# Second expert layer of a two-layer model by pairs of experts, with the residual and the gates gathered with the rows

## What was changed

The second expert layer no longer goes by single experts. `choose_pairs` gives each token one of 28 unordered pairs of experts and sorts the 8192 tokens into 91 tiles of 128 slots, each of one pair. `attend_batches` writes `z` into rows of 258 values in DRAM, and `choose_pairs` writes the sum of the two residuals and the two gates behind it in the same row. In each of 91 steps `route_pairs` gathers such rows once, runs both experts of the pair on them, adds gate times output of both and the residual from PSUM and the gathered row, normalises in the tile, and scatters the 128 finished rows to the output with an indirect DMA; empty slots carry an index out of bounds and are left out. `expert_out`, the second gathers and the plain output DMAs are gone from this layer. GpSimd adds the two residuals in `attend_batches`. The first expert layer loses only arguments that it didn't use. In the diff `PAIR_STEPS` is 91 and `ROW` is 258.

```diff
 SLOT_TILES = 2 * NT + 32
+PAIRED = 8
+NPAIR = PAIRED * (PAIRED - 1) // 2
+PAIR_STEPS = (TOK + NPAIR * (P - 1)) // P
+ROW = 2 * D + 2
+NOWHERE = 65536.0
...
-            def gather(q):
-                t, m = q // per_batch, q % per_batch
-                if q % (BPG * per_batch) == 0:
-                    chunks = -(-(t // BPG + 1) * S // CH)
-                    for u in range(2):
-                        pool.wait_ge(rows_out[u], 16 * len(range(u, chunks, 2)))
-                if m == 0 and t >= GOT:
-                    pool.wait_ge(added, t - GOT + 1)
-                nc.gpsimd.indirect_dma_start(got[t % GOT][:, m, :], None, c.expert_out[0:(t // BPG + 1) * S * P, :],
-                                             bass.IndirectOffsetOnAxis(ex.slots[:, q:q + 1], 0)).then_inc(gathered[t % GOT], 16)
...
-            def first_sum(t):
-                dve.wait_ge(gathered[t % GOT], 16 * BLK * TOPK * (t // GOT + 1))
-                wait_past(dve, added, t)
-                for j in range(BLK):
-                    at = BLK * t + j
-                    s = nc.vector.scalar_tensor_tensor(out=sum1[:, j, :], in0=got[t % GOT][:, TOPK * j, :],
-                                                       scalar=ex.gates[:, at, 0:1], in1=c.rows[:, at, :],
-                                                       op0=ALU.mult, op1=ALU.add)
-                s.then_inc(half_added, 1)
-
-            def second_sum(t):
-                dve.wait_ge(half_added, t + 1)
-                wait_past(dve, kept, t - HELD + 1)
-                for j in range(BLK):
-                    s = nc.vector.scalar_tensor_tensor(out=total[:, t % HELD, j, :], in0=got[t % GOT][:, TOPK * j + 1, :],
-                                                       scalar=ex.gates[:, BLK * t + j, 1:2], in1=sum1[:, j, :],
-                                                       op0=ALU.mult, op1=ALU.add)
...
+def in_output_order(rows, m):
+    return rows.rearrange("(s g n) w -> n s g w", n=NPG, s=B)[m]
+def choose_pairs(nc, c, ex, pairs, logit, groups):
...
+        @block.sync
+        def _(sp):
+            sp.wait_ge(vector_did, vec(0, "second_gate"))
+            for k in range(CHUNKS):
+                for m in range(NPG):
+                    sp.dma_start(in_output_order(c.pair_rows, m)[:, k * WIDE:(k + 1) * WIDE, D:],
+                                 groups[m * B:(m + 1) * B, k * WIDE:(k + 1) * WIDE, :]).then_inc(c.gates_out, 16)
...
+            for u in range(CHUNKS):
+                nc.tensor.matmul(rank_bank[u][:, 0:WIDE * NPAIR], every[:, :], chunk(chosen, u), start=True, stop=True
+                                 ).then_inc(counted, 1)
+            for j in range(NT):
+                mm = nc.tensor.matmul(total_bank[:, 0:NPAIR], every[:, :], chosen[:, j, :], start=j == 0, stop=j == NT - 1)
+            mm.then_inc(totalled, 1)
+            for u in range(CHUNKS):
+                pe.wait_ge(copied, u + 1)
+                nc.tensor.matmul(rank_bank[u][:, 0:WIDE * NPAIR], back[:, :], chunk(chosen, u), start=True, stop=True
+                                 ).then_inc(ranked, 1)
+            for k in range(PARTS):
+                pe.wait_ge(lows_done, k + 1)
...
+        def _(dve):
...
+            nc.vector.tensor_tensor(chosen[:, :, :], bcast(pair[:, :], NPAIR), along(pair_f[:, :], NT), ALU.is_equal
+                                    ).then_inc(vector_did, 1)
+            nc.vector.tensor_tensor(top_first[:, :], best[:, 0, :], best[:, 1, :], ALU.is_gt).then_inc(vector_did, 1)
...
+            did("second_part")
+            for k in range(TOPK):
+                nc.vector.tensor_tensor(left[:, k, :], top[:, 1 - k, :], part[:, 1 - k, :], ALU.subtract).then_inc(vector_did, 1)
+                did(("first_left", "second_left")[k])
+                nc.vector.tensor_tensor(groups[:, :, D + k], left[:, k, :], part[:, k, :], ALU.add).then_inc(vector_did, 1)
+            for u in range(CHUNKS):
...
+            nc.vector.tensor_tensor(per_tile[:, 1:, 0], per_tile[:, 1:, 0], pad[:, 0:NPAIR - 1], ALU.add).then_inc(vector_did, 1)
+            did("padded")
+            line = lambda ap: ap.rearrange("p e j -> p (e j)")
+            nc.vector.tensor_tensor_scan(line(scan[:, :, :]), line(ones[:, :, :]), line(per_tile[:, :, :]), 0.0,
+                                         ALU.mult, ALU.add).then_inc(vector_did, 1)
+            nc.vector.tensor_tensor_scan(until[:, :], ones[:, 0, 0:NPAIR], tiles[:, :], 0.0, ALU.mult, ALU.add).then_inc(vector_did, 1)
+            did("scan")
+            for u in range(CHUNKS):
+                dve.wait_ge(ranked, u + 1)
+                s = nc.vector.tensor_tensor(place[:, u * WIDE:(u + 1) * WIDE, :],
+                                            rank_bank[u][:, 0:WIDE * NPAIR].rearrange("p (j e) -> p j e", e=NPAIR),
+                                            scan[:, :, u * WIDE:(u + 1) * WIDE].rearrange("p e j -> p j e"), ALU.add)
+            s.then_inc(vector_did, 1)
+            did("place")
+            nc.vector.tensor_tensor(placed[:, :, :], place[:, :, :], chosen[:, :, :], ALU.mult).then_inc(vector_did, 1)
+            did("placed")
+            nc.vector.tensor_reduce(slot[:, :], placed[:, :, :], AX.X, ALU.add).then_inc(vector_did, 1)
+            did("slot")
...
+def route_pairs(nc, c, ex, pairs, out):
...
+    S, BATCH, RING, DEEP, LEAD, LAG = PAIR_STEPS, 8, 12, 3, 14, 10
...
+        @block.gpsimd
+        def _(pool):
+            pool.wait_ge(c.tokens_out[ex.name], 16 * 4 * NPG)
+            pool.wait_ge(c.gates_out, 16 * 4 * NPG)
+            def gather(s):
+                wait_past(pool, turned, s - FETCHED + 1)
+                wait_past(pool, added, s - FETCHED + 1)
+                nc.gpsimd.indirect_dma_start(rows_sb[:, s % FETCHED, :], None, c.pair_rows,
+                                             bass.IndirectOffsetOnAxis(pairs.take[:, s:s + 1], 0)).then_inc(fetched[s % FETCHED], 16)
+            def scatter(s):
+                pool.wait_ge(kept, s + 1)
+                nc.gpsimd.indirect_dma_start(rows_out, bass.IndirectOffsetOnAxis(pairs.put[:, s:s + 1], 0), total[:, s % HELD, :], None,
+                                             bounds_check=TOK - 1, oob_is_err=False).then_inc(scattered[s % HELD], 16)
+            for s in range(-LEAD, S + LAG):
+                if 0 <= s + LEAD < S:
+                    gather(s + LEAD)
+                if 0 <= s - LAG:
+                    scatter(s - LAG)
+            for u in range(HELD):
+                pool.wait_ge(scattered[u], 16 * len(range(u, S, HELD)))
+        @block.sync
+        def _(sp):
+            for s in range(S):
+                if 2 * s % LOADED == 0:
+                    experts = experts_of(mybir.EngineType.SP, s)
+                for j in range(2):
+                    r = (2 * s + j) % RING
+                    wait_past(sp, hid_ready, s - RING // 2 + 1)
+                    sp.dma_start(w1_now[r][:, :], flat(ex.w1[:, bass.ds(experts[2 * s % LOADED + j], 1), :])).then_inc(w1_in[r], 16)
...
+            def output(s, experts):
+                pe.wait_ge(hid_ready, s + 1)
+                wait_past(pe, added, s - 2)
+                for j in range(2):
+                    for k in range(2):
+                        w = flat(ex.w2[:, bass.ds(experts[j], 1), k * D:(k + 1) * D])
+                        mm = nc.tensor.matmul(y_bank[s % 3][:, j * D:(j + 1) * D], hid[s % DEEP][:, 2 * j + k, :], w,
+                                              start=k == 0, stop=k == 1)
+                mm.then_inc(y_made, 1)
...
+            def activate(s):
+                act.wait_ge(hid_made, s + 1)
+                wait_past(act, y_made, s - DEEP + 1)
+                for j in range(2):
+                    r = (2 * s + j) % RING
+                    for k in range(2):
+                        x = nc.scalar.activation(hid[s % DEEP][:, 2 * j + k, :], hid_bank[s % 3][:, (2 * j + k) * P:(2 * j + k + 1) * P],
+                                                 ACT.Gelu, bias=w1_now[r][:, H2 + k:H2 + k + 1])
+                x.then_inc(hid_ready, 1)
+            def root(k):
+                lo, count = BATCH * k % HELD, ends[k] - BATCH * k
+                act.wait_ge(eps_set, 1)
+                act.wait_ge(moments_done, ends[k])
+                wait_past(act, inverted, k - HELD // BATCH + 1)
+                nc.scalar.activation(std[:, lo:lo + count], moments[:, lo:lo + count, 1], ACT.Sqrt, bias=eps[:, 0:1]).then_inc(rooted, 1)
...
+        @block.vector
+        def _(dve):
+            def add_outputs(s):
+                row, done = s % FETCHED, s % HELD
+                gates = rows_sb[:, row, 2 * D:]
+                dve.wait_ge(y_made, s + 1)
+                dve.wait_ge(fetched[row], 16 * (s // FETCHED + 1))
+                wait_past(dve, added, s)
+                nc.vector.scalar_tensor_tensor(out=sum1[:, :], in0=y_bank[s % 3][:, 0:D], scalar=gates[:, 0:1], in1=rows_sb[:, row, D:2 * D],
```

(162 more changed lines are left out.)

290 lines of the change are left out of this document (209 added, 81 removed).

## The computation

```python
def _L1_ffn_ref(x, ...):                      # S, B, H = 256, 32, 128;  E, K, F = 8, 2, 256
    ...                                       # attention across the batch gives attn
    x1 = x + attn
    hn2 = layernorm(x1, ln2_w, ln2_b).reshape(s * b, h)
    logits = hn2 @ router_w.T
    rp = jax.nn.softmax(logits, axis=-1)
    topw, topi = jax.lax.top_k(rp, K)         # 2 of 8 experts for each token
    gates = jnp.sum(jax.nn.one_hot(topi, E, dtype=hn2.dtype) * topw[..., None], axis=1)
    hmid = jax.nn.gelu(jnp.einsum('th,ehf->tef', hn2, w1), approximate=False)
    y = jnp.einsum('tef,efh->th', hmid * gates[:, :, None], w2)
    return x1 + y.reshape(s, b, h)

x = _layernorm(x + _L1_ffn_ref(x, ...), axis=-1)     # the output
```

## Where the time went without the edit

| what | value |
| --- | --- |
| device time, median of 3 executions without the profiler | 2428.65 us (2428.12 to 2438.82) |
| span of the profiled execution, first to last instruction | 2280.3 us |
| the profiled execution's own device time beside that span | not stated in the page |
| mean granted clock of TensorE over the span | 0.919 of full speed |
| busy: PE, PEld, DVE, ACT, POOL | 1852.0, 1535.4, 1511.6, 1299.4, 1116.1 us |
| first and last row gather of the second expert layer (`route`) | begin at 1921.4 and 2167.8 us |
| row gathers of both expert layers | 296, 946 ns each |
| gathers of expert rows in the second layer | 128, 945 ns each |

### One profiled run, no edit

One profiled execution on the slowest core, in us unless ns is written; L12 is line 12 of the kernel. 1 busy time (PEld: TensorE's weight loads), 2 busy tenths in 40 slices (PEclk: granted clock), 3 DMA queues, 4 the chain that ended last, 5 costly groups with the idle time before them and its releaser, 6 DMA issues. The chain is left out here.

```text
span 2280.3 us, 52688 instructions
## 1 busy us (share of the span) xinstructions
PE 1852.0 (81%) x16756; PEld 1535.4 (67%) x16788; DVE 1511.6 (66%) x6102; ACT 1299.4 (57%) x3101; POOL 1116.1 (49%) x1382
## 2 busy tenths in 40 slices
PE   7799999999999789899948888769999946986510
PEld 6555555555555578899937777658999946975510
DVE  1587787888887658442248999768788847533355
ACT  3688888888888442345537888735455411664310
POOL 2233333333333131666668888424545532777765
PEclk9999999999999899999969999989999965997855
DMA  7899999999999410457721222210000001764443
GB/s 226 297 306 319 313 309 314 311 313 314 313 311 309 153 56 1 146 168 196 195 60 44 60 60 60 45 46 1 20 1 20 20 19 51 209 195 129 125 97 76
DMA packets 198091, 353.94 MB, mean 155 GB/s; under 512 B 25280, under 2 KB 145856, under 8 KB 196800
## 3 DMA queue, kind: packets, MB, share of 16 engines
q1 hardware_dynamic: 140752, 294.77, 39.8%
q0 software_dynamic: 17664, 36.21, 6.9%
q10 hardware_dynamic: 39408, 19.60, 3.0%
HBM read 165.87 MB, written 145.52 MB: 137 GB/s over the span
## 5 line engine op out<-in xcount | busy, mean ns | idle before, releaser
L179 POOL TENSOR_SCALAR_AFFINE_SELECT heads_raw_relative<-heads_raw_relative 128x508 f32<-128x508 f32 x256 | 166.6, 674 | 493.5 <-ACT heads_raw_relative L564 453.2
L1403 POOL DMA_INDIRECT moe_route_rows_sb<-tokens,moe_taken x296 | 280.0, 946 | 174.9 <-POOLq L59 62.0
L1564 DVE COPY moe_route_y<-moe_route_bank 128x128 f32<-128x128 f32 x296 | 86.0, 291 | 282.1 <-PE moe_route_bank L1461 268.1
L564 ACT COPY heads_raw_relative<-heads_rel_bank 128x768 f32<-128x768 f32 x247 | 199.0, 806 | 118.2 <-PE heads_rel_bank L459 117.8
L488 PE MATMUL attend_turn_bank<-ident,attend_score 128*128 128x128 f32 x1536 | 229.2, 285 | 21.9 <-ACT attend_prob_t L570 21.5
L488 PEld LDWEIGHTS attend_turn_bank<-ident,attend_score 128*128 128x128 f32 x1536 | 162.2, 141 | 117.1 <-ACT attend_prob_t L570 69.5
L570 ACT ACTIVATE attend_prob_t<-attend_turn_bank 128x384 f32<-128x384 f32 x512 | 225.2, 501 | 5.9 <-PE attend_turn_bank L488 5.9
L574 ACT ACTIVATE attend_score<-attend_score,attend_extreme 128x128 f32<-128x128 f32 x512 | 215.5, 421 | 9.1 <-DVE attend_extreme L621 8.8
L621 DVE CUSTOM_DVE_ANT_0 attend_score<-attend_score_bank,heads_relative 128x256 f32<-128x256 f32 x512 | 215.4, 421 | 0.0
L1503 ACT COPY moe_route_rows_t<-moe_route_bank 128x128 f32<-128x128 f32 x296 | 78.7, 266 | 210.8 <-PE moe_route_bank L1443 200.7
L1452 PE MATMUL moe_route_bank<-moe_route_rows_t,moe_route_w_now 128*128 128x128 f32 x1184 | 197.1, 292 | 0.4 <-ACT moe_route_rows_t L1503 0.4
(11 more groups left out here) (328 smaller groups left out, 5103.5 us busy)
## 6 DMA issues: line engine op xcount, KB each, us to landing
shear<-heads_raw_relative SPq DMA_DIRECT2D x128, 768.0 KB, 5.4
heads_relative<-shear SPq DMA_DIRECT2D x128, 768.0 KB, 6.6
moe_route_w_now<-moe_w SPq DMA_DIRECT2D x296, 129.0 KB
expert_out<-moe_route_y ACTq DMA_DIRECT2D x73, 256.0 KB
qk_heads<-heads_qk_out SPq DMA_DIRECT2D x32, 256.0 KB, 4.2
heads_qk<-qk_heads SPq DMA_DIRECT2D x128, 64.0 KB
tokens<-moe_z SPq DMA_DIRECT2D x8, 1024.0 KB, 3.9
moe_route_rows_sb<-tokens,moe_taken POOLq DMA_INDIRECT x296
```

The source lines that it names most:

```text
L179: m = nc.gpsimd.affine_select(out=future, in_=future, compare_op=ALU.is_ge, fill=-BIG, base=1 - P, pattern=[[0, QUAD], [1, P - 1]], channe ...
L564: nc.scalar.copy(raw[:, ring, 2 * half:2 * half + 2, :], r_bank[:, :, 0:W]).then_inc(rel_moved, 1)
L1403: nc.gpsimd.indirect_dma_start(rows_sb[:, s % TAKEN, :], None, c.tokens, bass.IndirectOffsetOnAxis(ex.taken[:, s // S, s % S:s % S + 1], 0 ...
```

## Forecast, written ahead of the run

GpSimd's indirect DMAs, one each 1.25 us, were taken to set the pace of most of the second expert layer. Stage 124 us less, choice 8 and residual sums 2 us more: 114 us less, so 2315 us, between 2290 and 2358.

## Measured

The edit saved 4.5% of the run time.

The kernel after takes 2323.05 us (median of 4 executions, 2315.99 to 2328.56) against 2432.44 us before (2428.12 to 2438.82). The ratio is 0.9552, with a 95% interval of 0.9525 to 0.9579: 4.5% faster, 109 us. The prediction was 2315 us, with 2290 to 2358 as its range.

The account below looks back on a forecast made before the run.

Parts of the forecast that it names:

- The price of an indirect DMA: Second expert layer: GpSimd issues one indirect DMA each 1.25 us; the 156 issues remaining after the first scatters take 195 us.
- GpSimd issuing without a pause: Second expert layer: GpSimd issues 16 or 17 indirect DMAs in every 20 us, setting the pace for most of it.
- The length of the stage: From the second expert layer's first row gather to the span's end: from 359 to about 235 us, 124 us less.
- TensorE beside it: Pair steps: TensorE takes 1.90 us at full clock, under GpSimd's 2.5, and 2.4 at clock 0.78; 10 us added for collisions.
- The choice of pairs: Choice before the second expert layer: operations on 1792 values and a scan add about 12 us, dropped steps save 4.
- GpSimd's additional sums in the attention stage: Attention stage: GpSimd's 16 additional sums of residuals mostly hide, costing 2 us.
- The other side: Pair steps: bounds-checked scatter or wide gather costs GpSimd 2.5 us, TensorE at half clock; stage 370 us, kernel 2450 us.
- The sum: Whole kernel: 124 us from the stage, less 8 for the choice and 2 for GpSimd's sums, gives 114 us, so 2315.

## Afterwards

### Why the prediction was right, and where its steps were off

**The main cause.** The change makes the second expert layer issue 182 indirect DMAs on GpSimd instead of 270, and that is where most of the time comes from. The kernel before with 88 of its gathers left out, and its sums fed from the remaining ones, took 2327.9 us, 0.9614 of its own time; the whole change has 0.9552 and 2323.05 us. In the other direction, 91 additional gathers that nobody reads brought the kernel after from 2323 to 2448 us, above the 2432 us of before. With its 91 scatters, the indirect DMAs that write the finished rows, made into plain stores of SyncE it took 2220.91 us. With scatters of half the rows, but as many, it took 2319.3 us: what counts is the number of instructions.

**The price of an indirect DMA: right.** The prediction priced each indirect DMA that falls away at the 1.25 us between GpSimd's issues. The additional gathers cost 1.34 us of the stage each. With 88 gathers fewer in the kernel before, the stage, from the first row gather of the second expert layer to the end, fell from 447.6 to 344.8 us, 1.17 us each. Leaving out half of the matmuls saved only 19 us, so TensorE doesn't set the stage.

**GpSimd issuing without a pause: not so in ordinary executions.** The prediction read from the page's trace that GpSimd issues 16 or 17 DMAs in every stretch of 20 us, and took this rhythm for the bound of both kernels. One stretch of that very trace has 13, where the last gathers wait until every tile is written:

```profile
2180.00:2200.00 20.00, 0.00 (x0) 0.00 (x0) 12.78 (x52) 1.58 (x2) 11.54 (x13) 0.50 0.35 91
```

In a second trace of the unchanged kernel before it issued 124 in 200 us of the steps, one each 1.61 us, and in the kernel after 122 in 220 us, one each 1.80 us. Even with 91 gathers more it was one each 1.64 us. So the stage isn't GpSimd's issue time alone: each DMA adds its price, and a further time comes on top.

**The length of the stage: mis-sized on both sides, and the difference right by luck.** The prediction had 359 us before and 235 us after. Ordinary executions have 447.6 and 333.3 us. The page before showed an execution with a span of 2280.3 us, while the median of 2428.65 us stood right beside it; that gap of nearly 150 us was not asked about. A second trace of the unchanged kernel had a span of 2430.2 us. Taking 1.3 us for each issue, some 97 us of the stage remain in the kernel before (270 issues) and 97 us in the kernel after (182 issues). The prediction had 8 us for before, from the page, and allowed for no such time after. As the missing part is about the same on both sides, the difference came out: 124 us predicted, 114 measured. Nothing in the prediction said that it would be; in the other edited kernels the same remainder ran from 73 to 115 us.

**TensorE beside it.** The prediction put a pair step at 1.90 us at full clock and 2.4 us at a clock of 0.78, and added 10 us for collisions. In 220 us of the steps of the kernel after the granted clock was 0.83 and TensorE was busy 155 us. With plain stores, where GpSimd has half the issues, a step took 2.3 us at a clock of 0.99 with TensorE busy 88% of the time, 0.4 us over the 1.90. So TensorE was near, as said, and half its matmuls were worth 19 us.

**The choice of pairs.** Forecast: 8 us more. Measured from the last instruction of the attention stage to the first row gather: 62.1 us in the second trace of before, 68.8 us after, 6.7 us more. The scan over 1792 values took 3.89 us where 512 took 1.23, and an operation on 1792 values took 2.02 us where 512 took 0.69.

**GpSimd's additional sums in the attention stage.** Forecast: 2 us. The stage took 367.3 us before and 368.5 us after, from its first to its last instruction.

**The other side.** The prediction's strongest way to be wrong was a scatter with bounds check, or a gather of wide rows, at 2.5 us of GpSimd, with TensorE at half its clock. The scatter takes 1006 ns and the wide gather 969 ns, against 953 for the gathers of expert rows in the second trace of before, and the granted clock is 0.83 in the steps.

**The sum.** The stage gives 114 us, the choice and the attention stage take back 8, and the medians differ by 109 (the two traces have 103 us between their spans). The predicted 2315 us is 8 us under the measured 2323.

**What stays open.** What fills the 97 us, and why one execution of before had almost none of it. The traces show where it appears. In the second trace of before, VectorE started an instruction 7.14 us after the instruction that it alone depended on, while GpSimd issued on at 1.25 us; in the quick execution of the page the same two instructions follow each other within 0.1 us. In the kernel after, VectorE's first sum of a step waited 104.9 us in 19 waits whose end the profile puts down to nobody. The quick execution gained its time in the two stages that issue indirect DMAs step after step; the attention stage before the last of them took the same time in it, 367.5 against 367.3 us. But an additional 91 DMAs left the remainder nearly as it was (100 us against 97). That the issues hold up the completions of other engines is a guess; no run changed it by itself.

### What to carry to other kernels

Where a stage issues many indirect DMAs on GpSimd, count instructions, not rows or bytes: here one more cost 1.34 us and one fewer saved 1.17 us. Scatters of 64 rows took the kernel 2319 us where those of 128 rows took 2323, and a gather of rows of 258 values is issued in 969 ns where one of 128 values takes 953. So put into one gathered row all that a later gather would fetch, and give regular transfers to another queue: with plain stores this kernel was another 102 us faster, though its rows landed in the wrong places. The Trainium skill, page "DMA: Bandwidth & Descriptors", section "Issuing engine by pattern", names GpSimd for indirect DMAs; no run here tried them elsewhere. Before a trace is used for sums, its span has to be held against the measured time; where they differ, the stages can't be sized from it. A difference of two stages can still come out, as it did here, but only if what is missing happens to be equal on both sides.

### What was not expected of the hardware

One program showed two speeds in the stages with dense indirect DMAs: 358.9 and 447.6 us for the same 270, with equal issue times (945 and 953 ns). GpSimd's idle time in such a stage wasn't usable: with some 97 us of it in the kernel after, 91 more DMAs still cost 1.34 us of the stage each.
